# Quantised gate written in place, without a ring and its copies, in the up stage of a gated cross-attention block

**Profiler page.** One profiled execution on the slowest core, in us unless ns is written; L12 is line 12 of the kernel. 1 busy time (PEld: TensorE's weight loads), 2 busy tenths in 40 slices (PEclk: granted clock), 3 DMA queues, 4 the chain that ended last, 5 costly groups with the idle time before them and its releaser, 6 DMA issues.

```text
span 1269.9 us, 17857 instructions
## 1 busy us (share of the span) xinstructions
PE 1071.7 (84%) x5596; PEld 547.0 (43%) x5596; DVE 992.9 (78%) x1524; ACT 642.9 (51%) x998; POOL 52.2 (4%) x44
## 2 busy tenths in 40 slices
PE   3368999999849999999999989899900099999998
PEld 2235666666525445555444433344400044444444
DVE  6968888898788777777659999999989985555550
ACT  4754544453333444444449889766679922222220
POOL 0320000000000000000002122000000000000000
PEclk9658999999989999999999999999955599999999
DMA  9530222220402333333557778422369544444441
GB/s 313 200 119 18 83 84 83 79 86 36 157 34 105 119 140 148 133 149 132 203 206 261 249 248 261 170 110 105 149 246 308 206 166 166 166 166 165 166 175 56
DMA packets 65304, 195.65 MB, mean 154 GB/s; under 512 B 6512, under 2 KB 9712, under 8 KB 63216
## 3 DMA queue, kind: packets, MB, share of 16 engines
q1 hardware_dynamic: 65264, 195.16, 42.6%
HBM read 118.59 MB, written 76.55 MB: 154 GB/s over the span
## 4 chain that ended last, share of the span: by engine, by line
PE 46%; DVE 31%; issue 12%; ACT 5%; DMA 3%; DVEq 1%; SPq 1%; ACTq 0%; POOL 0%; POOLq 0%
PE bank L1240 20%; PE bank L1279 17%; DVE arena L723 4%; DVE arena L700 4%; DVE arena L517 3%; PE bank L1292 3%; ACT arena L916 2%; DVE arena L719 2%; DVE arena L626 2%; PE bank L1189 2%; DVE arena L691 2%; DVE arena L492 1%; DVE arena L433 1%; DVE arena L524 1%; DVE arena L488 1%
## 5 line engine op out<-in xcount | busy, mean ns | idle before, releaser
L1240 PE MATMUL bank<-arena 128*128 (+1 forms) x2304 | 509.9, 380 | 14.6 <-ACT arena L1000 13.1
L1240 PEld LDWEIGHTS bank<-arena 128*128 128x128 f16 x2304 | 221.8, 98 | 282.5 <-ACT arena L1000 24.9
L1279 PE MATMUL bank<-arena 128*128 128x512 f16 x1008 | 217.7, 379 | 0.0
L1000 ACT ACTIVATE arena<-bank 128x512 f32<-128x512 f32 x180 | 106.1, 589 | 157.2 <-PE bank L1240 118.1
L1279 PEld LDWEIGHTS bank<-arena 128*128 128x128 f16 x1008 | 98.6, 98 | 118.9
L1084 ACT ACTIVATE arena<-arena 128x1024 int16<-128x1024 f32 x42 | 48.2, 1149 | 163.5 <-DMA arena<-up_scratch 132.0
L778 DVE SCALAR_TENSOR_TENSOR arena<-arena 128x1024 int16<-128x1024 int16 x48 | 61.4, 1280 | 74.8 <-ACT arena L1084 74.4
L1292 PE MATMUL bank<-arena 128*128 128x512 f16 x144 | 33.6, 399 | 95.7 <-DVE arena L787 95.7
L618 DVE TENSOR_REDUCE arena<-arena 128x1024 f32 (+1 forms) x48 | 58.5, 1218 | 65.0 <-ACT arena L1000 65.0
L1189 PE MATMUL bank<-arena 128*128 128x512 f16 x384 | 88.2, 379 | 9.2 <-DVE arena L506 9.1
L1158 PE MATMUL bank<-arena 128*128 128x512 f16 x384 | 92.5, 392 | 1.5 <-issue 1.5
(11 more groups left out here) (192 smaller groups left out, 1461.3 us busy)
## 6 DMA issues: line engine op xcount, KB each, us to landing
arena<-up_scratch SPq DMA_DIRECT2D x84, 512.0 KB, 4.9
gate_scratch<-arena SPq DMA_DIRECT2D x48, 512.0 KB, 2.6
arena<-gate_scratch SPq DMA_DIRECT2D x48, 512.0 KB, 4.3
up_scratch<-arena SPq DMA_DIRECT2D x48, 512.0 KB, 3.8
arena<-in_x SPq DMA_DIRECT2D x8, 1024.0 KB, 14.4
h_scratch<-arena SPq DMA_DIRECT2D x8, 1024.0 KB, 4.8
arena<-h_scratch SPq DMA_DIRECT2D x8, 1024.0 KB, 4.8
out<-arena SPq DMA_DIRECT2D x7, 1024.0 KB, 4.4
```

The source lines that it names most:

```text
L1000: nc.scalar.activation(STG[:, k % 3, o % 2, :], banks[o % MM][:, :], ACT.Copy).then_inc(stg_ready, 1)
L1240: last = nc.tensor.matmul(banks[o % MM][:, :], W[:, o, a, k, :], XT[:, cx, x_part, k, :], start=i == 0, stop=i == 3 * KD - 1)
L1279: last = nc.tensor.matmul(banks[par * TPC + tt][:, :], part[:, par, o, tt * P:(tt + 1) * P], WD[:, o // KD, :, a, o % KD, :], start=i == 0 ...
```

**Timings so far.**

| What | Value |
|---|---|
| Median of three runs | 1273.16 us |
| Profiled execution, its span | 1269.9 us |
| PE busy in the span | 1071.7 us (84%) |
| DVE busy | 992.9 us (78%) |
| ACT busy | 642.9 us (51%) |
| POOL busy | 52.2 us (4%) |
| First half: first and last uint16 sigmoid (L691) begin | 664.6 and 807.0 us |
| Second half: first uint16 sigmoid (L719), last product (L723) begin | 812.2 and 925.8 us |
| Peak of one up product, 128x512 (L626), mean of 96 | 680 ns |
| A peak of a 128x1024 unit in the gate stage (L619), mean of 48 | 1209 ns |

**Task.**

```python
def act_qdq(x):
    scale = jnp.maximum(jnp.max(jnp.abs(x)) / 32767, 1e-12)
    return jnp.clip(jnp.round(x / scale), -32768, 32767) * scale

x = act_qdq(x)
up = act_qdq(x @ lpbq_dequant(w_up).T)        # (4096, 512) @ (512, 1536)
gate = act_qdq(x @ lpbq_dequant(w_gate).T)    # (4096, 512) @ (512, 1536)
sig = clip(round(sigmoid(gate) * 65536), 0, 65535) / 65536
gate = act_qdq(gate * sig)
o = act_qdq(gate * up)
return o @ lpbq_dequant(w_down).T
```

**Patch.** ScalarE writes the int16 gate straight into G; the ring GQ, the copies of VectorE and GpSimd, and their event are gone. The first half is written out in place of a loop of four turns, with one accumulator column for every unit, so the fold of maxima at each turn is gone. The peak of gate times sigmoid is taken one unit later than its sigmoid is made integer. Up peaks are taken once per unit of 1024 columns, and staging buffers are freed by unit. The second half works on pairs of units: two integer sigmoids, one up peak, two products; the scale that the products need is computed inside its first pair, and ScalarE no longer waits there for the last gate peak. Of the diff, declarations of events and of GQ are left out:

```diff
--- before.py
+++ after.py
@@ -126,10 +126,10 @@
         c_g, c_u, c_gg, c_p, c_out = (small([1]) for _ in range(5))
         tmp = small([4])
         g_peak, g_top = small([UNITS]), small([UNITS])
-        u_peak = small([2 * UNITS])
+        u_peak = small([UNITS])
         top_i, top_sq = small([1], I16), small([1], U16)
         top_sig, top_g = small([1]), small([1])
-        gg_acc, gg_run = small([2 * UPC]), small([2 * UPC])
+        gg_acc = small([UNITS])
         p_acc, p_run = small([UPC]), small([UPC])
 
         W_RAW = view(144 * KB, [OT, D], F32)
@@ -619,11 +618,11 @@
                 nc.vector.tensor_reduce(col(g_peak, r), unit, axis=AX.X, op=ALU.max,
                                         apply_absolute_value=True).then_inc(stg_peaked, 1)
 
-            def peak_of_up(c, o, late=False):
-
-                dve.wait_ge(stg_ready, at((c + CHUNKS) * OT + o))
-                product = LU[:, o // 2, bass.ts(o % 2, CHUNK)] if late else STG[:, o // 2 % 3, o % 2, :]
-                nc.vector.tensor_reduce(col(u_peak, c * OT + o), product, axis=AX.X, op=ALU.max,
+            def peak_of_up(c, k, late=False):
+
+                dve.wait_ge(stg_ready, at((c + CHUNKS) * OT + 2 * k + 1))
+                unit = LU[:, k, :] if late else STG[:, k % 3].rearrange("p a b -> p (a b)")
+                nc.vector.tensor_reduce(col(u_peak, c * UPC + k), unit, axis=AX.X, op=ALU.max,
                                         apply_absolute_value=True).then_inc(up_peaked, 1)
 
             for tt in range(TPC):
@@ -682,51 +680,59 @@
             step(nc.vector.tensor_tensor(top_g, top_i, top_sq, ALU.mult))
 
 
-            with dve.Fori(0, CHUNKS // 2) as c:
-                for k in range(2 * UPC):
-                    q = c * (2 * UPC) + k
-                    if k % 2 == 0:
-                        peak_of_up(c, k)
-                    dve.wait_ge(sig_ready, at(q))
-                    nc.vector.tensor_scalar(SQ[:, k % 4, :], GB[:, k % 4, :], 65536.0, 65535.0, ALU.mult,
-                                            ALU.min).then_inc(sq_ready, 1)
-                    if k == 0:
-                        dve.wait_ge(gg_folded, at(c - 1))
-                    dve.wait_ge(sq_ready, at(q))
-                    if k % 2:
-                        peak_of_up(c, k)
-                    else:
-                        nc.vector.tensor_copy(G[:, q, :], GQ[:, k % 4, :])
-                    nc.vector.tensor_tensor_reduce(SJ[:, k % 4, :], GQ[:, k % 4, :], SQ[:, k % 4, :], -1.0, 0.0,
-                                                   op0=ALU.mult, op1=ALU.max,
-                                                   accum_out=gg_acc[:, k:k + 1]).then_inc(gg_peaked, 1)
-                dve.wait_ge(gg_peaked, at(c * (2 * UPC) + 2 * UPC - 1))
-                nc.vector.tensor_tensor(gg_run, gg_run, gg_acc, ALU.max).then_inc(gg_folded, 1)
-            dve.wait_ge(gg_folded, at(CHUNKS // 2 - 1))
-            step(nc.vector.tensor_reduce(gg_row, gg_run, axis=AX.X, op=ALU.max))
+            def sigmoid_int(q):
+                dve.wait_ge(sig_ready, at(q))
+                if q >= 4:
+                    dve.wait_ge(gg_peaked, at(q - 4))
+                nc.vector.tensor_scalar(SQ[:, q % 4, :], GB[:, q % 4, :], 65536.0, 65535.0, ALU.mult,
+                                        ALU.min).then_inc(sq_ready, 1)
+
+            def gated_peak(q):
+                dve.wait_ge(sq_ready, at(q))
+                nc.vector.tensor_tensor_reduce(SJ[:, q % 4, :], G[:, q, :], SQ[:, q % 4, :], -1.0, 0.0,
+                                               op0=ALU.mult, op1=ALU.max,
+                                               accum_out=gg_acc[:, q:q + 1]).then_inc(gg_peaked, 1)
+
+            for q in range(UNITS):
+                sigmoid_int(q)
+                if q > 0:
+                    gated_peak(q - 1)
+                if q % 2:
+                    peak_of_up(q // (2 * UPC), q // 2 % UPC)
+            gated_peak(UNITS - 1)
+            dve.wait_ge(gg_peaked, at(UNITS - 1))
+            step(nc.vector.tensor_reduce(gg_row, gg_acc, axis=AX.X, op=ALU.max))
             step(nc.vector.tensor_tensor(gg_row, gg_row, top_g, ALU.max), "gg_row")
-            dve.wait_ge(peaks, PK["product"])
-            step(nc.vector.tensor_scalar(tmp[:, 1:2], s_g, 1.0 / 65536.0, None, ALU.mult))
-            step(nc.vector.tensor_scalar(tmp[:, 2:3], gg_all, tmp[:, 1:2], None, ALU.mult))
-            scale_of(s_gg, i_gg, tmp[:, 2:3], QMAX)
-            step(nc.vector.tensor_scalar(c_gg, i_gg, tmp[:, 1:2], None, ALU.mult))
-
-
-            def second_half(c, late=False):
-                for k in range(2 * UPC):
-                    q = c * (2 * UPC) + k
-                    dve.wait_ge(sig2_ready, at(q))
-                    nc.vector.tensor_scalar(SQ[:, k % 4, :], GB[:, k % 3, :], 65536.0, 65535.0, ALU.mult,
-                                            ALU.min).then_inc(sq2_ready, 1)
+
+            def product_scale():
+                dve.wait_ge(peaks, PK["product"])
+                step(nc.vector.tensor_scalar(tmp[:, 1:2], s_g, 1.0 / 65536.0, None, ALU.mult))
+                step(nc.vector.tensor_scalar(tmp[:, 2:3], gg_all, tmp[:, 1:2], None, ALU.mult))
+                scale_of(s_gg, i_gg, tmp[:, 2:3], QMAX)
+                step(nc.vector.tensor_scalar(c_gg, i_gg, tmp[:, 1:2], None, ALU.mult))
+
+
+            def second_half(c, first=False, late=False):
+                for k in range(UPC):
+                    for e in range(2):
+                        q, r = c * (2 * UPC) + 2 * k + e, 2 * k + e
+                        dve.wait_ge(sig2_ready, at(q))
+                        nc.vector.tensor_scalar(SQ[:, r % 4, :], GB[:, r % 3, :], 65536.0, 65535.0, ALU.mult,
+                                                ALU.min).then_inc(sq2_ready, 1)
                     peak_of_up(c + CHUNKS // 2, k, late)
-                    dve.wait_ge(sq2_ready, at(q))
-                    nc.vector.scalar_tensor_tensor(G[:, q, :], SQ[:, k % 4, :], c_gg, G[:, q, :], ALU.mult,
-                                                   ALU.mult).then_inc(gg_ready, 1)
-
-            with dve.Fori(0, CHUNKS // 2 - 1) as c:
+                    if first and k == 0:
+                        product_scale()
+                    for e in range(2):
+                        q, r = c * (2 * UPC) + 2 * k + e, 2 * k + e
+                        dve.wait_ge(sq2_ready, at(q))
+                        nc.vector.scalar_tensor_tensor(G[:, q, :], SQ[:, r % 4, :], c_gg, G[:, q, :], ALU.mult,
+                                                       ALU.mult).then_inc(gg_ready, 1)
+
+            second_half(0, first=True)
+            with dve.Fori(1, CHUNKS // 2 - 1) as c:
                 second_half(c)
             second_half(CHUNKS // 2 - 1, late=True)
-            dve.wait_ge(up_peaked, at(2 * UNITS - 1))
+            dve.wait_ge(up_peaked, at(UNITS - 1))
             step(nc.vector.tensor_reduce(u_row, u_peak, axis=AX.X, op=ALU.max), "u_row")
             dve.wait_ge(peaks, PK["up"])
             step(nc.vector.tensor_scalar(tmp[:, 0:1], u_all, d_u, None, ALU.mult))
@@ -993,7 +999,7 @@
                     return
                 if o % 2 == 0:
                     if up:
-                        act.wait_ge(up_peaked, at((c - CHUNKS) * OT + o - 5))
+                        act.wait_ge(up_peaked, at((c - CHUNKS) * UPC + k - 3))
                     else:
                         act.wait_ge(stg_peaked, at(c * UPC + k - 3))
                     act.wait_ge(st_stg[k % 3], (c * (UPC // 3) + k // 3 + 1) * 16)
@@ -1023,25 +1029,19 @@
             step(nc.scalar.activation(top_sig, top_i, ACT.Sigmoid, scale=s_g), "top_sig")
             for s in range(3):
                 act.wait_ge(st_v[s], (CHUNKS + 1) * 16)
-            with act.Fori(0, CHUNKS // 2) as c:
-                for k in range(2 * UPC):
-                    q = c * (2 * UPC) + k
-                    act.wait_ge(ld_gb[k % 4], (c * 3 + k // 4 + 1) * 16)
-                    act.wait_ge(gg_peaked, at(q - 4))
-                    if k % 2:
-                        act.wait_ge(g_kept, at(c * UPC + k // 2 - 2))
-                    nc.scalar.activation(GQ[:, k % 4, :], GB[:, k % 4, :], ACT.Copy, scale=c_g).then_inc(gi_ready, 1)
-                    take_mm(c + CHUNKS, k, up=True)
-                    act.wait_ge(gi_ready, at(q))
-                    nc.scalar.activation(GB[:, k % 4, :], GQ[:, k % 4, :], ACT.Sigmoid, scale=s_g).then_inc(sig_ready, 1)
+            for q in range(UNITS):
+                act.wait_ge(ld_gb[q % 4], (q // 4 + 1) * 16)
+                nc.scalar.activation(G[:, q, :], GB[:, q % 4, :], ACT.Copy, scale=c_g).then_inc(gi_ready, 1)
+                take_mm(q // (2 * UPC) + CHUNKS, q % (2 * UPC), up=True)
+                act.wait_ge(gi_ready, at(q))
+                nc.scalar.activation(GB[:, q % 4, :], G[:, q, :], ACT.Sigmoid, scale=s_g).then_inc(sig_ready, 1)
 
             def second_half(c, late=False):
```

(19 more changed lines are left out.)

**Outcome.** Change in run time: -1.6%.

The changed kernel takes 1253.18 us (median of four runs, 1252.52 to 1253.91) against 1272.98 us before: a ratio of 0.9841, 95% interval 0.9826 to 0.9857, so 19.8 us less by the medians. The profiled spans are 1252.0 and 1269.9 us.

The account below looks back on a forecast made before the run. VectorE was taken to pace the first half; TensorE's 246 us floor from 661 us plus stalls, then the last peak and products, ends the stage near 914 instead of 927 us: 1273 less 13 is 1260 us, range 1253 to 1269.

Parts of the forecast that it names:

- when TensorE's products begin, and how long they took: Up stage: 96 products from 661 us, 246 us plus a few us of stalls, last product near 910 us.
- forecast of the first half: First half of the up stage: 128 to 133 us, as VectorE's saving would not all arrive.
- VectorE sets the pace before: First half before the change: VectorE spends about 145 us on 48 units, 3.0 us each; 12 matmuls need about 2.56 us.
- in-place writing takes away its copies and the disturbance by GpSimd: First half, VectorE: 24 copies (10.2 us, 4.0 us waits) go; gated peak 1366 to 1218 ns, integer sigmoid 719 to 688.
- what the written-out form is worth: First half, VectorE: later placing of the peaks hides some 5 us of semaphore waits; no separate gain named for writing out.
- DMA as a brake: First half: DMA already 0.87 busy at 267 GB/s, with 15.0 us of ScalarE's waits on gate loads, limits the gain.
- VectorE's own sums: First half: with copies, folds, peak work, GpSimd's disturbance and waits reduced, VectorE would need about 118 to 122 us.
- The wider up peaks: First half, VectorE: one peak of about 1209 ns replaces two of 680 ns, saving 0.15 us per unit, 3.6 us per half.
- the second half, forecast at 112 us: Second half of the up stage: 112 us, as VectorE loses only 3 us beside products of 1276 ns.
- slower through later loads or a long program: Up stage: written-out half and faster pace make gate loads land later; ScalarE waits, 5 us longer, 1278 us; slower's chance 0.06.

**Why the prediction was right in direction and short in size.**

The prediction was 13 us saved, to 1260 us with a range of 1253 to 1269; 19.8 us were measured (1253.18 against 1272.98 us, ratio 0.9841), at the lower edge of the range, and just below it by the ratio (0.9841 of the 1273.16 us known then is 1252.9).

**The main cause.** VectorE paced the first half of the up stage, and TensorE starved behind it. The change took enough off VectorE that TensorE never waits: its 96 products took 248.8 us in place of 267.1, with its idle time behind ScalarE at 0.0 us in place of 13.2. All that follows moved forward unchanged. Two things took the load off. Writing the first half out, with ring and copies kept, brought it from 145.1 to 136.0 us and the kernel to 1264.15 us (ratio 0.9922); writing the gate in place on top of that brought it to 122.8 us and the kernel to 1251.61 us (0.9851, interval 0.9835 to 0.9868; the whole change 0.9841, 0.9826 to 0.9857). Nothing else of the change is needed for its gain. The shares depend on the order, though: with all of the change but the in-place writing the kernel took 1256.12 us (0.9892), with a first half of 128.4 us, and TensorE never waited there either. The order of peaks, the folds and the wider peaks did part of the work of the missing copies. What writing in place gives with the loop kept was not run.

**The step that failed: when TensorE's products begin, and how long they took.** The prediction had them run from 660 to 919 us before, 259 us, and would have them start at 661 us and take 246 us and a few us of stalls, to a last product near 910 us and a stage end near 914, which is the 13 us of its forecast against the 927 us before. In the trace of the kernel before they begin at 652.7 us, 9 us before ScalarE converts the first gate unit (661.9 us), and took 267.1 us. In the changed kernel they begin at 654.5 us and end at 903.3 us, with no wait among them: 18.3 us less than before. The start that was put 6.5 us too late and 3 us of stalls that did not come, less 2.8 us by which the 248.8 us exceed 246, make the 6.7 us between 910 and 903.3. VectorE finished 5.9 us behind, in place of 4, so that the stage ended at 909.2 us. From TensorE's first product to its end it took 254.7 us where it was 274.4: 19.7 us, the whole of the measured gain.

Its forecast of the first half is not what made it short: the kernel with the first half at 128.4 us, inside the forecast 128 to 133, had its products in the same 248.8 us. Before the change TensorE first waited at 718.3 us, 66 us into its products; with a first half of 129.0 us or less it no longer ran dry.

**Right: VectorE sets the pace before, and in-place writing takes away its copies and the disturbance by GpSimd.** With GpSimd's copies gone the gated peak, at most 2070 ns before, was never above 1222 ns, neither in the changed kernel nor in one that was only written out and left those copies out. Without VectorE's own copies, but written out and with GpSimd's kept, the kernel took 1257.24 us and its first half 129.0 us. The kernel before shows the collision in its timeline (742 to 746 us):

```profile
742.79 1.04 POOL L1335 COPY arena<-arena 128x1024 int16 x1 [4.22 <-ACT arena L1033]
...
743.00 1.90 DVE L700 CUSTOM_DVE_ANT_0 arena<-arena 128x1024 bf16<-128x1024 int16 x1
...
744.84 0.68 DVE L626 TENSOR_REDUCE arena<-arena 128x512 f32 x1
```

Here 742.79 is the start and 1.04 the length in us. L1335 is GpSimd's copy, L700 the gated peak, which takes 1.90 us under it, and 1.22 us undisturbed; L626, the up peak, took at most 687 ns, under such copies too (762 to 765 us):

```profile
762.18 1.99 POOL L1335 COPY arena<-arena 128x1024 int16 x1 [5.57 <-ACT arena L1033]
...
763.20 0.68 DVE L626 TENSOR_REDUCE arena<-arena 128x512 f32 x1
```

**Mis-sized: what the written-out form is worth.** The prediction put about 5 us on VectorE's waits on its own last result, and credited their end to the later place of the peaks. With nothing changed but the loop written out for VectorE, the first half lost 9.3 us (145.1 to 135.8) and the kernel about 8 us. From the start of an integer sigmoid to that of the instruction that waits for it, it was 0.92 us in the loop and 0.72 us written out for the 24 units where an up peak comes next, and 0.84 and 0.71 us for the 24 where a copy does. VectorE's idle time behind the integer sigmoids fell by 7.6 us in all, from 9.5 to 1.9, and GpSimd's copies cost it 2.3 us less. In the changed kernel the next instruction is the gated peak of the unit before, which needs nothing of this sigmoid, and it starts after 0.61 us (740.29 to 740.90):

```profile
740.29 0.69 DVE L687 TENSOR_SCALAR arena<-arena 128x1024 uint16<-128x1024 f32 x1 [0.41 <-ACT arena L1037]
740.90 1.22 DVE L692 CUSTOM_DVE_ANT_0 arena<-arena 128x1024 bf16<-128x1024 int16 x1
...
742.04 1.21 DVE L625 TENSOR_REDUCE arena<-arena 128x1 f32<-128x1024 f32 x1
743.17 0.68 DVE L687 TENSOR_SCALAR arena<-arena 128x1024 uint16<-128x1024 f32 x1
743.77 1.22 DVE L692 CUSTOM_DVE_ANT_0 arena<-arena 128x1024 bf16<-128x1024 int16 x1
```

So the later place of the peak is worth another 0.11 us each time, which the changed kernel no longer needs, as it then waits for ScalarE. The page "VectorE: DVE Perf Modes" of the Trainium skill, section "The DRAIN you can't avoid", tells of a measurement in which a semaphore after each of eight copies costs nothing extra; here, against those 0.61 us, a wait on the last result costs 0.10 to 0.11 us written out and 0.23 to 0.31 us in the loop, and the measurement decides.

**Missed: DMA as a brake.** The prediction held the first half to 128 to 133 us, since DMA was busy 0.87 at 267 GB/s and ScalarE waited 15.0 us for gate loads. The first half took 124.4 us. DMA went to 0.92 at 302 GB/s from 760 to 780 us (over the whole half, from 246 to 289 GB/s) and a load landed 0.8 us later, but the waits vanished. In the kernel a load is issued when VectorE has read its buffer, so the waits were, by this account, VectorE's lateness seen from ScalarE. With only the loop written out for VectorE and ScalarE they had halved, to 7.6 us, with the same traffic per unit.

**Off, without effect: VectorE's own sums.** The first half was to need 118 to 122 us of VectorE. The terms named for it (copies and their waits 14.2 us, folds 2, peaks 3.6, GpSimd's disturbance 8.5, waits 5) add up to 33.3 us and would leave 112 us of the 145; it was busy for 113.1 of the 124.4 us, and waited for ScalarE for the rest. So the sum does not come out of its terms, and one of these, the waits, was too small besides. The wider up peaks were to save 0.15 us per unit and do (1213 ns against two of 680). But the second half, forecast at 112 us by VectorE's sum, took 118.3 us, as TensorE paced it. With narrow peaks and the second half left as before, and only the loop written out and the gate in place, the kernel took 1251.61 us.

**Not the case: slower through later loads or a long program.** The prediction's way to a slower kernel was that gate loads land later and ScalarE waits on each, for 5 us in all. ScalarE waited for no gate load.

**What to carry to other kernels.**

When one engine paces a stage, add up what stands between its instructions as well as the instructions: here such idle time behind 48 instructions was 7.6 us more in a loop, while removing both copies took 13.2 us off the first half. Set the other engine's floor from its first instruction of the stage to its last, as the trace has them, and expect little more than that: once TensorE no longer waited, further savings on VectorE only shortened what VectorE had left behind TensorE's last product, by a few us. And a wait on a transfer whose issue hangs on the slow engine can be that engine's lateness, and no limit of the transfers.

**What the runs showed of the hardware that was not expected.**

- The same VectorE pair, an integer sigmoid and an up peak that waits for its end, starts 0.92 us apart in a loop and 0.72 us apart written out; with a copy as the waiter it is 0.84 and 0.71 us. Whether the values of the waits or the addresses, both of which come from registers in the loop, make the difference was not separated.
- GpSimd's copy of 128x1024 int16 lengthens whichever of two VectorE instructions it meets, the gated peak to at most 2070 ns and the integer sigmoid to at most 1447 ns, and never the up peak: the gated peak in the kernel before (mean 1366 ns against 1218), the integer sigmoid when all but the in-place writing was changed (820 ns against 688). The sum lost was about the same, 8.6 and 6.8 us.
- DMA ran at 302 GB/s, reads and writes mixed and 0.92 busy, at a cost of only 0.8 us in the landing time of a load.
- After a wait of 3.92 us TensorE's granted clock was 0.50 from 812 to 814 us and 0.65 from 814 to 816 us; with both engines' first half written out it was 0.60 from 804 to 808 us, after a wait of 2.72 us; with VectorE's alone it stayed at 1.00, after one of 1.89 us.
